# Preparing batch 1 before the first tile in a fused graph-attention, graph-convolution kernel

### What is the reference?

```python
# L0: attention
h = x @ W                                    # per batch
s1, s2 = h @ a1, h @ a2                      # one number per node
e = leaky_relu(s1[:, :, None] + s2[:, None, :], 0.2) * adj
h0 = elu(softmax(e, axis=2) @ h + beta * h)
x = layernorm(x + h0)
# L1: graph convolution
deg = adj.sum(axis=1); dis = where(deg > 0, rsqrt(deg), 0)
norm_adj = adj * dis[:, None] * dis[None, :]
x = layernorm(x + norm_adj @ (x @ W1) + bias)
```

### What was edited?

Both h of batch 0 and h of batch 1 are made ahead of the first tile, and tiles 0 to 3 of batch 0 no longer have h as filler. The x blocks for this land in eight separate places. The row `a` lands on one partition and is spread by a matmul with a row of ones. The adjT blocks land in places of their own (in x1 and in rows of adj_sb that are loaded later) and are rounded by ACT or DVE and split by POOL or DVE. Row sums of adj, which DVE did alone, are dealt out to ACT and DVE; they are rooted in four groups in place of two. The loads have a new order. The matmuls with adjT_lo become conditional from step 7 on and not from step 8 on. Pieces that the text does not speak of are left out of the diff.

```diff
-        a_bc = s2b[:, C * D:C * D + 2 * D]
+        a_row = s2b[0:1, C * D:C * D + 2 * D]
+        one_row = elu[0:1, 0:P]
...
+        bank_h1 = bank_acc + [bank_att, bank_mix] + bank_acc[0:2]
...
-            return batch_live(b + 1) and b >= 0 and t < 4
-
-        def x0_part(buffer, q):
-
-            return buffer[:, q // 2, :, q % 2 * 2 * P:(q % 2 + 1) * 2 * P]
-
-        def deg_group(b, t):
...
+        def early_raw(b, q):
+
+            if b == 1 and q < 2:
+                return xT_sb[:, q, :, :]
+            s = T + 2 * q if b == 0 else 2 * q
+            return x1[:, s:s + 2, :]
+
+        def early_part(b, low, q):
+
+            if b == 0:
+                return (gt_lo if low else gt_hi)[:, q // 2, :, q % 2 * 2 * P:(q % 2 + 1) * 2 * P]
+            if q < 2:
+                return (xs_lo if low else xs_hi)[:, q, :, :]
+            return adjT_hi[:, T - 1 if low else T - 2, (q - 2) * 4 * P:(q - 1) * 4 * P].rearrange("p (c n) -> p c n", c=C)
+
+        def adjT_raw(k):
+
+            if k == T // 2:
+                return x1[:, T:T + 4, :].rearrange("p s d -> p (s d)")
+            return adj_sb[:, k + T // 2 if k < T // 2 else k, :]
+
+        def deg_group(n):
+
+            return {-2: 0, 0: 1, 4: 2, 5: 3}.get(n)
...
-        def adjT_step(b, t):
-
-            k = T * b + t + 3 if isinstance(b, int) else -1
-            return k if 0 <= k < T else None
-
-        def deg_steps(b, t):
-
-            m = T * b + t + T // 2 if isinstance(b, int) else T
-            return (m,) if m < T else ()
...
+            def load_early(b, q):
+                sp.dma_start(early_raw(b, q), xT[b * PAIRS + q]).then_inc(early_in[b][q], 16)
...
             def load_adj(t):
+                if t == 4:
+                    sp.wait_ge(adjT_split[0], 1)
+                elif t > 4:
+                    sp.wait_ge(adjT_split[t], 1)
                 sp.dma_start(adj_sb[:, t, :], adj[t]).then_inc(adj_in[t], 16)
 
             def load_adjT(k):
-                sp.dma_start(adjT_raw[k % 2], adjT[k]).then_inc(adjT_in[k % 2], 16)
+                if k == 4:
+                    sp.wait_ge(early_split[0][0], 1)
+                    sp.wait_ge(early_split[0][1], 1)
+                elif k > 4:
+                    sp.wait_ge(adjT_split[k - 4], 1)
+                sp.dma_start(adjT_raw(k), adjT[k]).then_inc(adjT_in[k], 16)
...
-            load_xT(0, 0)
+            load_early(0, 0)
+            sp.dma_start(a_row, a).then_inc(a_in, 16)
             sp.dma_start(w0_raw, W0).then_inc(w0_in, 16)
-            sp.dma_start(a_bc, a.to_broadcast([P, 2 * D])).then_inc(a_in, 16)
-            load_xT(0, 1)
+            load_early(0, 2)
+            load_early(0, 1)
+            load_early(1, 3)
+            load_early(1, 0)
+            load_early(1, 2)
+            load_early(0, 3)
             sp.dma_start(beta_bc[:, :], beta.to_broadcast([P, 1])).then_inc(beta_in, 16)
+            load_early(1, 1)
+            load_adj(1)
             sp.dma_start(w1_raw, W1).then_inc(w1_in, 16)
+            load_adjT(0)
+            load_adjT(2)
+            load_adjT(1)
+            load_adj(3)
+            load_adj(0)
+            load_adjT(4)
+            load_xT(2, 0)
+            load_adjT(5)
+            load_adj(2)
+            sp.wait_ge(deg_done[0], 1)
+            load_x(0, 0, 0)
+            sp.wait_ge(early_split[1][3], 1)
+            load_x(0, 0, 3)
+            sp.wait_ge(early_split[1][2], 1)
+            load_x(0, 0, 2)
+            load_x(0, 0, 1)
+            load_adjT(3)
+            load_adjT(6)
+            load_adj(4)
+            load_adjT(7)
+            load_xT(2, 1)
+            load_adj(5)
             sp.dma_start(bias_bc[:, :], bias.to_broadcast([P, D])).then_inc(bias_in, 16)
-            load_adj(0)
-            load_xT(0, 2)
-            load_xT(0, 3)
-            for t in range(1, T // 2):
-                load_adj(t)
-            load_adjT(0)
-            load_adj(4)
-            load_adjT(1)
-            load_adj(5)
-            load_x(0, 0, 0)
-            load_xT(1, 0)
-            load_xT(1, 1)
             load_adj(6)
-            load_x(0, 0, 1)
             load_adj(7)
-            load_x(0, 0, 2)
-            load_x(0, 0, 3)
-            for k in range(2, T):
-                sp.wait_ge(adjT_checked, k - 1)
-                load_adjT(k)
-                if k in (2, 3):
-                    load_xT(1, k)
-            load_xT(2, 0)
-            load_xT(2, 1)
             broadcast_s2(1)
             sp.wait_ge(adjT_checked, T)
...
+            def rest_of_early_x(b, q):
+
+                pool.wait_ge(early_rounded[b][q], 1)
+                pool.tensor_tensor(early_part(b, True, q), early_raw(b, q), early_part(b, False, q).bitcast(F32),
+                                  ALU.subtract).then_inc(early_split[b][q], 1)
+
+            def rest_of_adjT(k):
+
+                pool.wait_ge(adjT_rounded[k], 1)
+                pool.tensor_tensor(adjT_lo[:, k, :], adjT_raw(k), adjT_hi[:, k, :].bitcast(F32),
+                                  ALU.subtract).then_inc(adjT_split[k], 1)
+
+            rest_of_early_x(0, 0)
+            rest_of_early_x(0, 1)
+            rest_of_early_x(1, 3)
+            rest_of_early_x(1, 1)
...
-                k = adjT_step(b, t - 1)
-                if k is not None:
-                    pool.wait_ge(adjT_rounded, k + 1)
-                    pool.tensor_tensor(adjT_lo[:, k, :], adjT_raw[k % 2], adjT_hi[:, k, :].bitcast(F32),
-                                       ALU.subtract).then_inc(adjT_split, 1)
-                i = deg_group(b, t)
+                i = deg_group(n)
                 if i is not None:
-                    cols = slice(4 * i, 4 * i + 4)
+                    cols = slice(2 * i, 2 * i + 2)
                     pool.wait_ge(deg_clamped, i + 1)
-                    pool.tensor_tensor(dis[:, cols], deg[:, cols], neg_half[:, :], ALU.pow).then_inc(deg_rooted, 1)
+                    pool.tensor_tensor(dis[:, cols], deg[:, cols], neg_half[:, 0:2], ALU.pow).then_inc(deg_rooted, 1)
+                if n == -3:
+                    rest_of_early_x(1, 0)
+                    rest_of_adjT(1)
+                if n == -1:
+                    rest_of_adjT(2)
+                    rest_of_adjT(3)
...
+            def round_adjT(k):
+
+                act.wait_ge(adjT_in[k], 16)
+                if k >= T - 2:
+                    act.wait_ge(h_done, 2 * T)
+                nc.scalar.activation(adjT_hi[:, k, :], adjT_raw(k), ACT.Copy).then_inc(adjT_rounded[k], 1)
+
+            def check_adjT(k, i):
+
+                act.wait_ge(adjT_split[k], 1)
+                act.wait_ge(h_done, T)
+                wait(act, adjT_checked, i)
+                nc.scalar.activation(check_junk, adjT_lo[:, k, :].bitcast(F32), ACT.Abs,
+                                     accum_out=rest_sum[:, k:k + 1]).then_inc(adjT_checked, 1)
+
+            def degree(m, last=None):
+
+                act.wait_ge(adj_in[m], 16)
+                if last is not None:
+                    act.wait_ge(deg_done[last], 1)
+                nc.scalar.activation(junk[m // 4], adj_sb[:, m, :], ACT.Copy,
+                                     accum_out=deg[:, m:m + 1]).then_inc(deg_done[m], 1)
...
+            round_v()
+            round_early_x(0, 1)
+            round_h(0, 0, 0, bank_h0[0])
+            round_early_x(1, 2)
+            round_early_x(1, 3)
+            round_h(0, 0, 1, bank_h0[1])
+            round_early_x(0, 3)
+            round_h(0, 0, 2, bank_h0[2])
+            round_early_x(1, 0)
+            round_h(0, 0, 3, bank_h0[3])
+            round_h(0, 0, 4, bank_h0[4])
+            round_w1()
+            round_h(0, 0, 5, bank_h0[5])
+            round_h(0, 0, 6, bank_h0[6])
+            round_h(0, 0, 7, bank_h0[7])
+            copy_s2(0)
+            round_adjT(0)
+            round_adjT(2)
+            round_h(1, 1, 0, bank_h1[0])
...
+                if n == -3:
+                    round_h(1, 1, 1, bank_h1[1])
+                    round_h(1, 1, 2, bank_h1[2])
+                    check_adjT(0, 0)
+                    round_h(1, 1, 3, bank_h1[3])
+                    round_h(1, 1, 4, bank_h1[4])
+                if n == -2:
+                    degree(0)
+                    round_h(1, 1, 5, bank_h1[5])
+                    round_h(1, 1, 6, bank_h1[6])
+                if n == -1:
+                    round_h(1, 1, 7, bank_h1[7])
+                    round_adjT(3)
+                    check_adjT(1, 1)
+                    round_adjT(5)
+                if n == 0:
+                    check_adjT(2, 2)
+                if n == 1:
+                    check_adjT(3, 3)
+                    check_adjT(4, 4)
+                if n == 2:
+                    degree(4)
+                if n == 3:
+                    check_adjT(6, 5)
+                if n == 4:
+                    check_adjT(5, 6)
+                    degree(7, 4)
+                if n == 5:
+                    check_adjT(7, 7)
...
```

(173 more changed lines are left out.)

81 lines of the change are left out of this document (31 added, 50 removed).

### What did one profiled run look like?

One profiled execution on the slowest core, in us unless ns is written; L12 is line 12 of the kernel. 1 busy time (PEld: TensorE's weight loads), 2 busy tenths in 40 slices (PEclk: granted clock), 3 DMA queues, 4 the chain that ended last, 5 costly groups with the idle time before them and its releaser, 6 DMA issues.

```text
span 543.7 us, 10342 instructions
## 1 busy us (share of the span) xinstructions
PE 481.1 (88%) x3360; PEld 441.8 (81%) x3360; DVE 470.1 (86%) x1291; ACT 405.1 (75%) x757; POOL 400.8 (74%) x528
## 2 busy tenths in 40 slices
PE   3376787699999999999999999999999999999963
PEld 3366776599989899898989899989998998889943
DVE  4988975489989899999989999989899998999635
ACT  2457663678878986879788977898787978997642
POOL 0257986398759986799679976998689877877753
PEclk9768988799999999999999999999999999999988
DMA  6923112301113211140122312321113002200112
GB/s 220 407 62 113 40 58 71 106 20 40 21 58 98 79 41 58 41 132 25 22 98 73 85 20 60 98 78 41 59 59 116 2 2 98 90 10 2 39 40 78
DMA packets 25191, 38.87 MB, mean 71 GB/s; under 512 B 9392, under 2 KB 9520, under 8 KB 25136
## 3 DMA queue, kind: packets, MB, share of 16 engines
q1 hardware_dynamic: 25136, 38.18, 22.2%
HBM read 29.75 MB, written 8.42 MB: 70 GB/s over the span
## 4 chain that ended last, share of the span: by engine, by line
DVE 26%; PE 24%; DMA 17%; POOL 14%; ACT 9%; issue 8%; another core or an unknown queue 1%; SPq 0%; POOLq 0%; ACTq 0%; DVEq 0%
PE bank_att L772 10%; DMA s_rows_d<-s 8%; PE bank_acc L815 5%; DMA s2b<-s_rows_d 5%; DVE score L634 5%; DVE pt_lo L646 4%; DVE score L625 4%; PE bank_mix L772 3%; PE bank_pt L808 3%; POOL elu L367 3%; POOL x1s_lo L371 2%; ACT score L477 2%; POOL xs_lo L354 2%; DVE gt_lo L589 2%; ACT pt_hi L491 2%
## 5 line engine op out<-in xcount | busy, mean ns | idle before, releaser
L772 PE MATMUL bank_att<-h_hi,pt_hi 128*128 128x256 f32 x512 | 147.2, 287 | 10.1 <-DVE pt_lo L646 9.6
L772 PE MATMUL bank_att<-h_lo,pt_hi 128*128 128x256 f32 x512 | 145.4, 284 | 0.0
L772 PE MATMUL bank_att<-h_hi,pt_lo 128*128 128x256 f32 x512 | 145.4, 284 | 0.0
L772 PEld LDWEIGHTS bank_att<-h_hi,pt_hi 128*128 128x128 f32 x512 | 97.7, 191 | 21.4 <-DVE elu L655 11.2
L772 PEld LDWEIGHTS bank_att<-h_lo,pt_hi 128*128 128x128 f32 x512 | 97.7, 191 | 1.6
L772 PEld LDWEIGHTS bank_att<-h_hi,pt_lo 128*128 128x128 f32 x512 | 97.8, 191 | 0.0
L808 PE MATMUL bank_pt<-ident,score 128*128 128x128 f32 x512 | 71.6, 284 | 28.5 <-DVE score L612 27.9
L625 DVE SCALAR_TENSOR_TENSOR score<-score 128x1024 f32<-128x1024 f32 x64 | 82.9, 1296 | 15.0 <-ACT score L477 14.6
L371 POOL TENSOR_TENSOR x1s_lo<-elu,x1s_hi 128x256 fp32r<-128x256 f32 x64 | 68.6, 1071 | 32.1 <-ACT x1s_hi L502 26.1
L646 DVE TENSOR_TENSOR pt_lo<-bank_pt,pt_hi 128x512 fp32r<-128x512 f32 x128 | 82.7, 680 | 7.2 <-ACT pt_hi L491 5.2
L808 PEld LDWEIGHTS bank_pt<-ident,score 128*128 128x128 f32 x512 | 59.2, 145 | 32.8 <-DVE score L612 31.0
(11 more groups left out here) (121 smaller groups left out, 1124.3 us busy)
## 6 DMA issues: line engine op xcount, KB each, us to landing
xT_sb<-xT_d SPq DMA_DIRECT2D x32, 256.0 KB, 2.7
x<-x_d SPq DMA_DIRECT2D x32, 256.0 KB, 2.8
out_d<-x SPq DMA_DIRECT2D x32, 256.0 KB, 2.0
adj_sb<-adj_d SPq DMA_DIRECT2D x8, 512.0 KB, 7.5
x<-adjT_d SPq DMA_DIRECT2D x8, 512.0 KB, 3.3
s2b<-s_rows_d SPq DMA_DIRECT2D x7, 512.0 KB, 3.9
s2b<-W_d SPq DMA_DIRECT2D x1, 256.0 KB, 2.8
s2b<-a_d SPq DMA_DIRECT2D x1, 256.0 KB, 5.1
```

The source lines that it names most:

```text
L772: mm = pe.matmul(bank, lhs[l](p), rhs[r](p), start=first and j == 0, stop=last and j == len(passes) - 1, skip_group_check=skip)
```

### How long did it take before?

| Quantity | Value |
|---|---|
| Time, median of 3 runs | 545.21 us (544.97 to 545.75) |
| The profiled execution: time, span | 545.49 us, 543.7 us |
| Busy PE, DVE | 481.1 us (88%), 470.1 us (86%) |
| Busy ACT, POOL | 405.1 us (75%), 400.8 us (74%) |
| Mean granted TensorE clock | 0.962 of full speed |
| Data moved by DMA | 38.87 MB, mean 71 GB/s |

### What was predicted before the run?

The order of waits bounds tiles 0 to 6 of batch 0, nearly full TensorE the rest from about 107 us. 13 us from the broadcast plus 4 from tiles less 2 for the first tile: 15 us, so 530 us, range 522 to 538.

### What happened to the run time?

Change in run time: -3.6%.

The changed kernel takes 526.92 us (median of 9 runs, 522.31 to 528.36) against 546.18 us for the kernel before on the same chip (10 runs): a ratio of 0.9644, 95% interval 0.9616 to 0.9671. Its profiled execution has a span of 526.0 us against 543.7 us.

What follows compares the result with a forecast made beforehand.

Steps and rivals of the forecast that it cites:

- the term forecast at 13 us: The s2 broadcast of batch 1: of its 16.1 us of store and load back, some 13 us would be hidden.
- the term forecast at 4 us: Tiles of batch 0: lighter and evener tiles, with tiles 0 to 3 losing the h work, would gain 4 us.
- the first tile, forecast 2 us later: Start of tile 0: no earlier than 32.64 us, perhaps 2 us later, as DVE also splits h of batch 1 there.
- the 16.1 us of the s2 broadcast: Batch 1's s2 on the chain of waits before the change: store 10.46 us and load back 5.60 us.
- the store would go out around step 3 or 4: Batch 1's s2 store would go out then and land beside tile work; only the load back waits for the eighth score.
- a short wait of some 3 us: First score of batch 1: what is not hidden of the broadcast's 16.1 us would come back as a short wait.
- stays as loaded as before: DVE in batch 0's tiles: takes over five adjT rests, gives up three row sums of 1.13 us each, capping the gain.
- spreading a by a matmul: Kernel start: the 5.06 us landing of a would shorten by perhaps 3 us.
- h ahead fills TensorE's idle stretch from 20 to 30 us: Before tile 0: h of batch 1 would fill the stretch where TensorE was busy 0.23 of 10 us, clock 0.54.
- the part from batch 1 on is unchanged: From about 107 us on, TensorE is nearly full (97.57 of 100 us) and the change leaves that part alone.

### Why the time fell, and where the prediction went wrong

The prediction was a fall of 15 us to 530 us; the changed kernel takes 526.92 us, a ratio of 0.9644 (0.9616 to 0.9671). The total came out near by luck: of the 18.0 us that the kernel leads by at tile 8, the term forecast at 13 us measured 5.6 us, the term forecast at 4 us measured 11.4 us, and the first tile, forecast 2 us later, came 1.0 us earlier. The errors of the two main terms, 7.4 us each, cancel.

**Main cause.** Tiles 1 to 5 of batch 0 (from the elu of tile 0 to that of tile 5) fell from 47.2 to 35.8 us, 11.4 us of the 18.0 us that the kernel leads by at tile 8. DVE, the busiest engine in them, was busy 6.6 us less and idle 4.8 us less. Some 3 us of the 6.6 us were not work but time in which an operation of GpSimd held DVE up, which the profile counts as busy: in the kernel before one product of 128x4 took 1.87 us there (0.15 us for the other one) and five adjT roundings took 4.9 us (0.69 us each at best). Several limits stood side by side, and removing one alone brought little:

- GpSimd's low rests of adjT, 2.4 us each, delayed the x1s rests, for which ScalarE waited 10.6 us (0.5 us after). Four of them put back in the changed kernel brought tiles 1 to 5 to 41.5 us and the time to 531.5 us, by ScalarE's waits (6.0 us) and by holding up DVE. The same move in the old order brought nothing: with all eight rests on DVE the kernel before took 1.0015 of its time, and with the h of batch 1 ahead and the adjT reloads left out as well, tiles 1 to 5 grew from 42.9 to 46.6 us. There the rest and ScalarE's check stood one behind the other in one loop.
- ScalarE's check of an adjT block stood between the halves of pt_hi (the rounded transposes, whose rests DVE makes) and held up DVE. Put back there in the changed kernel, it brought tiles 1 to 5 to 40.4 us and the time to 529.8 us.
- The adjT landing loop (ScalarE's check frees the place, SyncE loads the next block, DVE rounds it) and the h work in the tiles hid each other. With the loads of adjT blocks 2 to 7 left out of the kernel before, the tiles stayed at 46.9 us; left out of one with the h of batch 1 ahead, they brought the tiles from 47.1 to 42.9 us.
- The h of batch 1 ahead, alone, made the kernel slower: 550.5 us, ratio 1.0082 (1.0055 to 1.011), with tile 0 7.3 us later and the tiles no faster. With the landing loop gone too the tiles fell by 4.0 us, but tile 0 came 8.3 us later, and the time was 546.7 us where it was 542.9 us with the h left in the tiles. (In both kernels with h ahead, batch 1's h was made from batch 0's x blocks, so its own x was neither loaded nor split.) No run here shows h ahead to pay by itself.

**Second cause.** The s2 broadcast of batch 1 was issued 17.4 us earlier, 5.0 us of that relative to the tiles, and tiles 6 to 8 took 5.6 us less (31.1 to 25.5 us). ScalarE's wait for it, 7.0 us before and 3.5 us after, accounts for 3.5 us of these; whether the rest is the broadcast's too was not separated.

**The step that failed first: of the 16.1 us of the s2 broadcast "some 13 us" are hidden and gained.** The rows that it summed were lengths on the chain, and a length on a chain is not exposed time. ScalarE, which needs the broadcast, waited only 7.0 us for it, and sending the store early in the kernel before gained 4.6 us (540.8 us, ratio 0.9909). The forecast that the store would go out around step 3 or 4 and leave a short wait of some 3 us was right: it went out at 63.6 us, between the elus of tiles 3 and 4 (60.0 and 67.5 us), and ScalarE waits 3.5 us. That is only half of the wait gone, not 13 us: store and load back, 10.2 and 5.9 us, are still on the chain, and sending the store 26 us earlier in the changed kernel gains another 5.8 us (520.9 us). The store stayed behind three adj loads that wait for DVE's splits.

**The step that was too small: "4 us from lighter and evener tiles".** It measured 11.4 us. The prediction said that DVE "stays as loaded as before" because it takes over five adjT rests and gives up three row sums. That balance left out the h rests (3.9 us with their copies), though the prediction has the h leave these tiles, and also the x roundings (0.8 us) and three of five adjT roundings (3.2 us, held time among them), and it looked at busy shares and not at the waits: 10.6 us of ScalarE's waits for GpSimd stood in the profile of before.

**The first tile.** The forecast was 2 us later; it came 1.0 us earlier (39.11 and not 40.10 us), within the spread of other kernels with nearly the same start (38.7 to 39.8 us), so about level. The first matmul of h began at 7.88 us and not at 9.04, so spreading a by a matmul brought at most 1.2 us and not 3. That h ahead fills TensorE's idle stretch from 20 to 30 us was right: 5.27 us busy and not 0.23, at a clock of 0.94 and not 0.54. With h ahead alone tile 0 came 7.3 us later. That the new dealing of x, adj and adjT work makes this good in the changed kernel is inferred, not tested.

**Right:** the part from batch 1 on is unchanged: TensorE is busy 97.57 and 96.97 of 100 us there, and from the elu of tile 8 to the end it is 425.3 and 425.6 us.

**Open.** The h ahead was not undone alone in the changed kernel, nor were the dealing of row sums and roundings, the new load order, and the adjT_lo matmuls that become conditional a step earlier. How much of DVE's 6.6 us belongs to which was read from the traces only. GpSimd's rests and ScalarE's checks were each put back alone, so how their shares of the 11.4 us overlap is not known.

### What carries over to other kernels?

Before pricing a transfer on the chain of waits, look up how long the engine that needs it stood waiting: here that was 7.0 us of a 16.1 us chain, and removing it brought 4.6 us. In a pipeline over several engines, list what each engine does between two hand-overs of the same tile; work that can stand anywhere in the step (a check, a row sum, a low rest) belongs behind the last hand-over, and a slower engine is the wrong place for it if others wait for what follows, or if it holds the faster engine up meanwhile. Where one move alone brings nothing or costs, as h ahead did (+0.8%), ask which limit is next before dropping it, and undo it alone in the finished kernel to see whether it pays: that run is missing here.

### What did the runs show of the hardware?

GpSimd and DVE held each other up. In the kernel before, DVE's mask operation took 3.14 us while GpSimd made an adjT rest, and 1.22 us in the tiles behind it. DVE's timeline:

```profile
22.08 1.23 DVE L625 SCALAR_TENSOR_TENSOR score<-score 128x1024 f32<-128x1024 f32 x1
23.45 3.14 DVE L634 CUSTOM_DVE_ANT_0 score<-score,adj_sb 128x1024 f32<-128x1024 f32 x1
```

and GpSimd's in the same stretch:

```profile
22.10 3.41 POOL L413 TENSOR_TENSOR adjT_lo<-x,adjT_hi 128x1024 fp32r<-128x1024 f32 x1 [20.50 <-DVE adjT_hi L743]
```

GpSimd's operation, begun 0.02 us behind DVE's first one, took 3.41 us where 2.4 us is usual, as if it had waited for that one to end. It ended at 25.51 us, and DVE's mask operation ended 1.08 us behind that, as if it had started only then. In the changed kernel the same held for an operation of 128x2, which took 1.52 us (0.15 us elsewhere) and ended as GpSimd did, at 36.6 us:

```profile
35.07 1.52 DVE L931 TENSOR_TENSOR dis<-dis,deg_pos 128x2 f32<-128x2 f32 x1
```

```profile
34.18 2.39 POOL L399 TENSOR_TENSOR adjT_lo<-adj_sb,adjT_hi 128x1024 fp32r<-128x1024 f32 x1 [2.62 <-ACT adjT_hi L498]
```

The profile counts the held time as busy. A row sum (one input) was not held: begun at 43.41 us in the kernel before, beside an adjT rest of GpSimd from 41.96 to 44.37 us, it took its usual 1.21 us. A rounding, one input too, was held: the adjT rounding begun at 62.64 us took 1.66 us, where that at 44.98 us took 0.69, and ended 0.56 us behind GpSimd's adjT rest (61.32 to 63.74 us). The Trainium skill, page "SBUF — State Buffer", section "Who interferes with whom", has a rule for this: a DVE instruction with two SBUF inputs and a GpSimd instruction that reads SBUF exclude each other for the whole instruction, and the one that started first wins. The mask operation, the product and GpSimd's 3.41 us agree with it.

The store of s2 moves 4 KB and took 10.46 and 10.21 us, longer than a 512 KB adjT load (3.3 us), and with the store sent early an adjT load issued 9 us behind it took 6.04 us.
